# Whitening stage: tokens kept by column modulo seven, moments by whole image pairs, and 31 unread products between the steps of the matrix chain

## What was changed

`XR` holds a pair's tokens by column modulo seven, then row, then window column; the relay writes it with 15 instructions for a pair in place of 25. The weights of the last products are then 112 neighbouring columns instead of every seventh. The moments go by whole pairs: seven transposes of the next pair stand ahead of 28 passes of this one, with two buffers of a whole pair each (in the memory of `qexp`) and two pairs of banks; the first pair's transposes stand ahead of the block's last `fc2`. In the chain `busy(k)` issues k products of 392 columns (one pass each, fp32r) into bank 7, which nobody reads: 31 in all.

```diff
-        tsb = [sb(f"tsb{i}", [TILE, 4, 2, CH + 1]) for i in range(2)]
+        tsb = [qexp[i][0:TILE].rearrange("p a n -> p (a n)")[:, 0:TILES * 2 * (CH + 1)]
+               .rearrange("p (t w c) -> p t w c", t=TILES, w=2) for i in range(2)]
...
-                dst = XR[:, bass.ds(b * 2 * TOK, 2 * TOK)].rearrange("p (y q) -> p y q", q=SIDE)
+                dst = XR[:, bass.ds(b * 2 * TOK, 2 * TOK)].rearrange("p (c y j) -> p j y c", c=WS, j=WROW)
+                far = WS - SHIFT
...
                     for r0, rn, y0 in rows:
-                        for j in range(WROW):
-                            cols = ((0, WS, WS * j + SHIFT),) if j < WROW - 1 else \
-                                ((0, WS - SHIFT, WS * j + SHIFT), (WS - SHIFT, SHIFT, 0))
-                            for c0, cn, q0 in cols:
-                                last = nc.gpsimd.tensor_tensor(
-                                    dst[:, y0:y0 + rn, q0:q0 + cn], src[:, i, j, r0:r0 + rn, c0:c0 + cn],
...
+                        for j0, jn, c0, cn, jd, cd in ((0, WROW, 0, far, 0, SHIFT),
+                                                       (0, WROW - 1, far, SHIFT, 1, 0),
+                                                       (WROW - 1, 1, far, SHIFT, 0, 0)):
+                            last = nc.gpsimd.tensor_tensor(
+                                dst[:, jd:jd + jn, y0:y0 + rn, cd:cd + cn],
+                                src[:, i, j0:j0 + jn, r0:r0 + rn, c0:c0 + cn],
...
                 if blk:
+                    for i in range(2):
+                        nc.gpsimd.memset(tsb[i][:, :, :, CH:CH + 1], 1.0).then_inc(s_ones, 1)
                     pool.wait_ge(w_dve, WSTEP["shift"])
...
-                    n = 2 * b + part
-                    act.wait_ge(tt_ready, n + 1)
-                    if n >= 2:
-                        act.wait_ge(cov_ready, n - 1)
-                    nc.scalar.activation(tsb[part][:, 0:tn, :, 0:CH],
-                                         PS[4 + part][0:TILE, 0:tn * 128].rearrange("p (t w c) -> p t w c", w=2, c=CH),
-                                         ACT.Copy)\
+                    if b >= 2 and part == 0:
+                        act.wait_ge(cov_ready, b - 1)
+                    act.wait_ge(tt_ready, 2 * b + part + 1)
+                    nc.scalar.activation(tsb[b % 2][:, t0:t0 + tn, :, 0:CH],
+                                         PS[2 * (b % 2) + part][0:TILE, 0:tn * 128]
+                                         .rearrange("p (t w c) -> p t w c", w=2, c=CH), ACT.Copy)\
                         .then_inc(tt_done, 1)
...
+            def transposes(b):
+                pe.wait_ge(relay_done, PAIRS + b + 1)
+                if b >= 2:
+                    pe.wait_ge(tt_done, 2 * b - 2)
+                for part, (t0, tn) in enumerate(WGROUPS):
+                    for t in range(tn):
+                        c0 = (b * TILES + t0 + t) * TILE
+                        last = nc.tensor.transpose(PS[2 * (b % 2) + part][0:TILE, t * 128:(t + 1) * 128],
+                                                   XR[:, c0:c0 + TILE], ident[:, :])
+                    last.then_inc(tt_ready, 1)
+
+            def moments(b):
+                pe.wait_ge(tt_done, 2 * b + 2)
+                if b < 2:
+                    pe.wait_ge(s_ones, 2)
+                for t in range(TILES):
+                    for w in range(2):
+                        last = mm(PS[7][CH * w:CH * w + CH, 0:CH + 1], tsb[b % 2][:, t, w, 0:CH], tsb[b % 2][:, t, w, :],
+                                  b == 0 and t == 0, b == PAIRS - 1 and t == TILES - 1)
+                last.then_inc(cov_ready, 1)
...
+                else:
+                    pe.wait_ge(gelu_done, 2 * (base + HALVES) - 1)
+                    transposes(0)
                 fc2(HALVES - 1)
...
-            pe.wait_ge(mres_done, 2 * HALVES)
             for b in range(PAIRS):
...
+                if b + 1 < PAIRS:
+                    transposes(b + 1)
+                moments(b)
+
+            def busy(k):
+                for _ in range(k):
+                    mm(PS[7][:, 0:TOK], centre_r[:, :], xh[:, :])
 
             pe.wait_ge(w_dve, WSTEP["fold2"])
             mm(PS[0][:, 0:CH + 1], dup[:, :], fold2[:, :]).then_inc(w_pe, 1)
+            busy(1)
             pe.wait_ge(w_dve, WSTEP["mom"])
             mm(PS[1][0:1, 0:128], mom[:, CH:CH + 1], ident[:, :]).then_inc(w_pe, 1)
+            busy(2)
             pe.wait_ge(w_dve, WSTEP["rows"])
             mm(PS[2][:, 0:CH], wrow[:, 0:128], wrow[:, 128:128 + CH]).then_inc(w_pe, 1)
+            busy(4)
             pe.wait_ge(w_dve, WSTEP["diag"])
             mm(PS[3][:, 0:1], gsum[:, :], wcol[:, DIAG:DIAG + 1]).then_inc(w_pe, 1)
+            busy(3)
             for i in range(1, WH_ITER):
                 pe.wait_ge(w_dve, WSTEP[f"p{i - 1}"])
                 mm(PS[4][:, 0:256], psig[:, 0, :], psig[:, :, :].rearrange("p a c -> p (a c)")).then_inc(w_pe, 1)
+                busy(2)
                 pe.wait_ge(w_dve, WSTEP[f"prod{i}"])
                 mm(PS[5][:, 0:128], prod[:, 0, :], prod[:, 1, :]).then_inc(w_pe, 1)
+                busy(1 if i < WH_ITER - 1 else 2)
...
                     for t in range(tn):
-                        tile = XR[:, b * IMG_TOK:(b + 1) * IMG_TOK].rearrange("p (n t) -> p n t", t=TILES)[:, :, t0 + t]
-                        last = mm(PS[n % 4][0:TILE, 128 * t:128 * (t + 1)], tile, wfin[:, :])
+                        c0 = (b * TILES + t0 + t) * TILE
+                        last = mm(PS[n % 4][0:TILE, 128 * t:128 * (t + 1)], XR[:, c0:c0 + TILE], wfin[:, :])
                     last.then_inc(o_ready, 1)
```

More of the change, by code:

```diff
@@ L235, in build @@
         relay_done = sem("relay_done")
-        tt_ready, tt_done, cov_ready = sem("tt_ready"), sem("tt_done"), sem("cov_ready")
+        tt_ready, tt_done, cov_ready, s_ones = sem("tt_ready"), sem("tt_done"), sem("cov_ready"), sem("s_ones")
         w_pe, w_dve, w_pool = sem("w_pe"), sem("w_dve"), sem("w_pool")
@@ L390, in pool_relay @@
                     rows = ((0, WS, WS * i + SHIFT),) if i < WROW - 1 else \
-                        ((0, WS - SHIFT, WS * i + SHIFT), (WS - SHIFT, SHIFT, 0))
+                        ((0, far, WS * i + SHIFT), (far, SHIFT, 0))
                     for r0, rn, y0 in rows:
-                        for j in range(WROW):
-                            cols = ((0, WS, WS * j + SHIFT),) if j < WROW - 1 else \
-                                ((0, WS - SHIFT, WS * j + SHIFT), (WS - SHIFT, SHIFT, 0))
-                            for c0, cn, q0 in cols:
-                                last = nc.gpsimd.tensor_tensor(
-                                    dst[:, y0:y0 + rn, q0:q0 + cn], src[:, i, j, r0:r0 + rn, c0:c0 + cn],
-                                    wcol[:, SHIFTC:SHIFTC + 1].rearrange("p (a b) -> p a b", a=1)
-                                    .to_broadcast([128, rn, cn]), ALU.subtract)
+                        for j0, jn, c0, cn, jd, cd in ((0, WROW, 0, far, 0, SHIFT),
[4 more added lines that the diff above has]
+                                src[:, i, j0:j0 + jn, r0:r0 + rn, c0:c0 + cn],
+                                wcol[:, SHIFTC:SHIFTC + 1].rearrange("p (a b c) -> p a b c", a=1, b=1)
+                                .to_broadcast([128, jn, rn, cn]), ALU.subtract)
                 last.then_inc(relay_done, 1)
@@ L411, in _ @@
             nc.gpsimd.memset(ones1[:, :], 1.0)
-            for i in range(2):
-                nc.gpsimd.memset(tsb[i][:, :, :, CH:CH + 1], 1.0)
             nc.gpsimd.memset(epsc[:, :], LN_EPS).then_inc(s_zero, 1)
@@ L1035, in _ @@
             N = float(IMAGES * IMG_TOK)
-            dve.wait_ge(cov_ready, 2 * PAIRS)
+            dve.wait_ge(cov_ready, PAIRS)
             wdone(nc.vector.tensor_copy(fold2[:, :], PS[7][:, 0:CH + 1]), "fold2")
@@ L1527, in _ @@
                     start(1)
[L1530 to L1537, removed]
-            pe.wait_ge(mres_done, 2 * HALVES)
-            for b in range(PAIRS):
[L1541 to L1553, removed]
+            for b in range(PAIRS):
+                if b + 1 < PAIRS:
[4 more added lines that the diff above has]
+                    mm(PS[7][:, 0:TOK], centre_r[:, :], xh[:, :])
             pe.wait_ge(w_dve, WSTEP["fold2"])
             mm(PS[0][:, 0:CH + 1], dup[:, :], fold2[:, :]).then_inc(w_pe, 1)
+            busy(1)
             pe.wait_ge(w_dve, WSTEP["mom"])
             mm(PS[1][0:1, 0:128], mom[:, CH:CH + 1], ident[:, :]).then_inc(w_pe, 1)
+            busy(2)
             pe.wait_ge(w_dve, WSTEP["rows"])
             mm(PS[2][:, 0:CH], wrow[:, 0:128], wrow[:, 128:128 + CH]).then_inc(w_pe, 1)
+            busy(4)
             pe.wait_ge(w_dve, WSTEP["diag"])
             mm(PS[3][:, 0:1], gsum[:, :], wcol[:, DIAG:DIAG + 1]).then_inc(w_pe, 1)
+            busy(3)
             for i in range(1, WH_ITER):
```

## The computation

```python
xt = jnp.transpose(x, (3, 0, 1, 2)).reshape(C, N)
mu = jnp.mean(xt, axis=1, keepdims=True)
f = xt - mu
fg = f.reshape(g, m, N)                       # 4 groups of 16 channels
cov = jnp.einsum('gmn,gkn->gmk', fg, fg) / (jnp.float32(N) - 1.0)
eye = jnp.eye(m, dtype=x.dtype)
cov = (1.0 - EPS) * cov + EPS * eye
trace = jnp.trace(cov, axis1=1, axis2=2)[:, None, None]
sigma = cov / trace
P = jnp.broadcast_to(eye, (g, m, m))
for _ in range(5):
    P = (3.0 * P - P @ P @ P @ sigma) / 2.0
wm = P / jnp.sqrt(trace)
f_hat = jnp.einsum('gmk,gkn->gmn', wm, fg).reshape(C, B, H, W)
out = gamma * jnp.transpose(f_hat, (1, 2, 3, 0)) + beta
```

## The kernel as it stood

| | |
|---|---|
| time, median of 3 | 735.86 us (730.49 to 735.93) |
| profiled execution | 736.83 us, its span 735.0 us |
| granted TensorE clock, mean of the span | 0.953 |
| busy: PE, PEld, VectorE, ScalarE, GpSimd | 92%, 55%, 70%, 49%, 29% |
| first transpose of the last part starts | 669.82 us |
| VectorE copies the sums (`fold2`) | 687.58 us |
| first product with `wfin` starts | 706.51 us |
| last eviction of the output starts | 731.17 us |
| the 16 stores | 196 KB each, 2.4 us from issue to landing (median) |
| GpSimd relay of the second block (L397) | 200 instructions, 55.3 us, 312 ns mean for 49 columns |
| GpSimd relay of the first block (L379) | 192 instructions, 44.6 us |

### Profiler output for the unedited kernel

The page is one execution under the profiler, slowest core; times in us unless marked ns, Lnnn a source line. Parts: engine busy times, 40 slices in busy tenths (PEclk is TensorE's granted clock), DMA queues, the critical chain, the costliest instruction groups (busy, mean ns, idle before and its releaser), DMA issues.

```text
span 735.0 us, 28099 instructions
## 1 busy us (share of the span) xinstructions
PE 677.9 (92%) x12090; PEld 403.0 (55%) x12090; DVE 515.6 (70%) x910; ACT 359.5 (49%) x629; POOL 213.7 (29%) x505
## 2 busy tenths in 40 slices
PE   4789999999999998899789999999999969999787
PEld 3456666666656654344356666666665533435467
DVE  3838887888888475799657888788887646881233
ACT  2356555455545547476255455545554555754200
POOL 5000221123212112476501223212311215995000
PEclk9569999999999999999889999999999999999759
DMA  7321211122112111000011122112212110000014
GB/s 197 79 59 43 70 56 54 51 81 64 50 54 79 62 30 48 1 1 1 23 41 56 52 72 67 56 53 71 72 50 66 58 40 12 2 1 2 1 39 136
DMA packets 47632, 37.64 MB, mean 51 GB/s; under 512 B 28564, under 2 KB 47124, under 8 KB 47508
## 3 DMA queue, kind: packets, MB, share of 16 engines
q1 hardware_dynamic: 41744, 33.09, 15.0%
q10 hardware_dynamic: 5764, 2.74, 1.4%
HBM read 18.15 MB, written 4.01 MB: 30 GB/s over the span
## 4 chain that ended last, share of the span: by engine, by line
PE 77%; DVE 8%; ACT 7%; issue 4%; DMA 2%; SPq 1%; POOL 0%; ACTq 0%; DVEq 0%; POOLq 0%
PE psum L1092 75%; ACT pt L548 5%; DVE nmax L856 2%; PE psum L1548 1%; PE psum L1322 1%; DMA XW<-x_dram 1%; DMA kexp<-ksb 1%; DVE XW L990 1%; ACT XW L495 1%; DVE lt L836 0%; DVE lt L839 0%; DVE lt L840 0%; DVE ly L841 0%; SPq L307 0%; DVE lt L834 0%
## 5 line engine op out<-in xcount | busy, mean ns | idle before, releaser
L856 DVE TENSOR_REDUCE nmax<-psum 113x16 f32<-113x784 f32 x128 | 118.8, 970 | 87.3 <-PE psum L1092 87.2
L437 POOL TENSOR_TENSOR att<-osb,rec 128x392 f32<-128x392 f32 x64 | 72.5, 1133 | 357.4 <-DMA rec<-dens 356.8
L548 ACT ACTIVATE pt<-psum 113x784 f32<-113x784 f32 x128 | 98.6, 824 | 90.0 <-PE psum L1092 90.0
L1092 PE MATMUL psum<-bt,rows_r 117*113 117x392 f32 x256 | 77.0, 404 | 3.5 <-DVE nmax L856 1.2
L1092 PE MATMUL psum<-kexp,qsb 32*49 32x196 f32 x2048 | 62.4, 346 | 2.7 <-DMA kexp<-ksb 1.9
L1092 PE MATMUL psum<-pt,vbd 113*32 113x49 f32 x4096 | 59.5, 209 | 4.5 <-ACT osb L555 4.0
L1092 PEld LDWEIGHTS psum<-pt,vbd 113*32 113x32 f32 x4096 | 50.6, 110 | 16.1 <-issue 14.9
L1092 PE MATMUL psum<-qexp,ksb 32*49 32x196 f32 x2048 | 58.2, 333 | 0.0
L507 ACT ACTIVATE lv<-psum,epsc 128x392 f32<-128x392 f32 x30 | 17.6, 587 | 82.6 <-PE psum L1092 82.6
L397 POOL TENSOR_TENSOR XW<-XW,wcol 128x49 f32<-128x49 f32 (+5 forms) x200 | 55.3, 312 | 7.6 <-DVE XW L990 7.4
L1092 PEld LDWEIGHTS psum<-bt,rows_r 117*113 117x113 f32 x256 | 40.7, 178 | 28.3 <-ACT pt L548 11.8
(11 more groups left out here) (186 smaller groups left out, 1153.1 us busy)
## 6 DMA issues: line engine op xcount, KB each, us to landing
rec<-dens SPq DMA_DIRECT2D x64, 196.0 KB
kexp<-ksb SPq DMA_DIRECT2D x128, 49.0 KB
qexp<-qsb SPq DMA_DIRECT2D x128, 49.0 KB, 2.4
XW<-x_dram SPq DMA_DIRECT2D x14, 196.0 KB, 4.3
out_dram<-XW SPq DMA_DIRECT2D x14, 196.0 KB, 2.4
dpk<-osb ACTq DMA_DIRECT2D x64, 12.2 KB
dens<-rpk SPq DMA_DIRECT2D x64, 12.2 KB, 1.8
conb<-c_all_dram ACTq DMA_DIRECT2D x1, 760.0 KB, 7.3
```

Of the source, the lines that this page charges most:

```text
L437: nc.gpsimd.tensor_tensor(att[:, 4 * part:4 * part + 4, :], osb[part][:, :].rearrange("p (a n) -> p a n", a=4), rec[part][:, :].rearrange( ...
L548: nc.scalar.activation(pt[grp][:, b:b + 2, :], SC[0:KROWS, b:b + 2, 0:BANK], ACT.Exp)\
L856: nc.vector.tensor_reduce(nmax[:, b:b + 2, grp, :], SC[0:KROWS, b:b + 2, 0:BANK].rearrange("p a (k m) -> p a k m", m=NTOK), AX.X, ALU.max, ...
L1092: return nc.tensor.matmul(o, a, b, start=start, stop=stop, **k)
```

## On the chip

Change in run time: -2.6%.

| | before | after |
|---|---|---|
| time, median | 734.77 us (5 runs, 730.49 to 735.93) | 715.59 us (5 runs, 712.68 to 717.28) |
| ratio, with its 95% interval | | 0.9744 [0.9704, 0.9785] |
| span of the profiled execution | 735.0 us | 715.4 us |
| granted clock, mean of the span | 0.953 | 0.979 |

A forecast was written before the change was run, and what follows sets the result against it. From 669.8 us to the end the prediction took waits on TensorE and between it and VectorE as the bound. Savings of 4 + 4.5 + 11 = 19.5 us gave about 716 us, 8 times in 10 between 710 and 724.

The forecast's parts named there:

- Last stage: From first product with wfin to the end: contiguous weights make two passes 0.22 us instead of 0.41; 11 us saved.
- just keeping up: Stores in the last stage: expected to just keep pace while it takes about 17 us instead of 28.5.
- the strided stage seemed free of the clock: Last stage before: 21 passes fill 4 us at either clock, so the strided load sets 0.2 us a pass.
- Moments: Stage before the matrix chain: two changes of kind a pair, not four, 2.4 us; earlier first transposes 1.8; together about 4 us.
- Matrix chain: 687.6 to 706.5 us: full clock shortens two products an iteration by about 0.6 and 0.4 us; about 4.5 us saved.
- a start-up that stays: Matrix chain: part of each product that full clock doesn't shorten, as only half of its streaming is lost; no size given.
- The clock: Matrix chain: unread products, about 0.16 us each, fit into the gaps and keep the clock full; about 4.5 us depends on it.
- the forecast's other case: Clock falls all the same: the chain stays, the last stage streams slowly at first; about 724 us.
- The way to a slower kernel: GpSimd's writes 112 columns apart make a pair 12 us instead of 6.9; about 741 us; slower by over 1%: 0.03.

## Review

### Why the prediction was right

The forecast was 716 us with a range of 710 to 724, and 715.59 us was measured. **The main cause is the step of the weights' columns in the last stage.** With every seventh column as weights the 112 passes take about 0.20 us each; with 112 neighbouring columns and the clock full they take 0.11. Putting the strided read back, alone, made the last stage 27.8 us in place of 17.7, with the clock full for all but 3.4 us of it; taking the new layout alone into the kernel before cut that stage from 28.5 to 20.3 us and the kernel to 723.1 us, a ratio of 0.9862 [0.9812, 0.9912].

The Trainium skill, "SBUF — State Buffer", section "Door 1: The DMA port swizzle", says that SBUF is read in lines of 16 bytes and that each access that crosses to a new line pays for it. With fp32 tokens seven columns apart (28 bytes), every access is on a line of its own, and at full clock the traces agree: 0.20 us a pass against 0.11. Only steps of one and of seven columns were run, so that the lines are the reason is not shown. In the Trainium skill, "TensorE: Matmul & The Clock Gate", section "LDWEIGHTS (loading the stationary operand)", a load of weights takes its columns divided by 1.2, in ns; by that, 112 columns are an estimated 93 ns. The contiguous pass of 0.11 us leaves room for such a load; the strided pass takes 0.20 us at full clock with the loading busy throughout, twice the estimate, and there the measurement decides.

Term by term:

- **Last stage, forecast 11 us, measured 10.8.** A pass was taken from the transposes, which read 112 neighbouring columns too and cost 0.11 us for one more. Measured, the 14 passes of a pair take 1.53 us (from eviction to eviction), 0.11 us each, and 4 us hold 39 instead of 21. Some 10.1 us are the step's; 0.6 us are the two bias products', which open the stage and now run at full clock. The stage was put at about 17 us, which is 11.5 below 28.5, and took 17.7. The stores "just keeping up" held as well: the end comes 3.8 us after the last eviction in place of 3.3.
- **Why the strided stage seemed free of the clock.** The forecast read 21 passes in 4 us at both clocks as proof that the load sets the pace. At 2.4 GHz that is so. At 1.2 GHz it didn't follow: with contiguous weights a pass takes 0.20 us there too, so that row says nothing of the load. The conclusion is carried by the row at 2.4 GHz beside the transposes' 0.11 us; that a strided pass takes the same at either clock is a coincidence of two costs.
- **Moments, forecast about 4 us, measured 4.35.** Counting what is paid at each change between transposes and products gave 1.87 us for a pair; 1.88 was measured, and eight times 0.29 are 2.3 us. Moving the first pair's transposes and copy ahead of the last fc2 was to save 1.8 us of waiting: TensorE stood idle for 20.71 - 18.89 = 1.82 us of the stage before and for 0.04 after. Together that is 4.1 us; the last 0.25 are not accounted for. With the old order put back, alone, the stage took its 20.7 us again; no run takes the two pieces apart.
- **Matrix chain, forecast 4.5 us, measured 3.8.** This is the term that was mis-sized. The two products of an iteration, 1.24 and 0.81 us at 1.2 GHz, were halved to 0.6 and 0.4 us; at 2.4 GHz they take 0.71 and 0.50. The forecast named a start-up that stays and gave it no price: from these rows it is an estimated 2 x 0.71 - 1.24 = 0.18 us of the one and 2 x 0.50 - 0.81 = 0.19 us of the other. Eight products at 0.1 us are 0.8 us, about what is missing (4.5 - 3.8).
- **The clock.** The forecast made the chain's gain hang on the unread products (23, not 31) holding the clock. They do: without them it fell to 1.2 GHz some 3.5 us into the chain, the chain took 18.7 us and not 15.2, and the last stage 20.1 and not 17.7; 3.5 + 2.4 = 5.9 us in all, where the forecast's other case had 8. Of these 8 the chain had 4.5, too much by the same start-up, which leaves about 3.5 for the last stage; there the clock was back after 5.3 us, and 2.4 us were lost. One unread product took about 0.18 us and not 0.16 (two in a row 0.62 us, four 0.98), and they did fit into the gaps. But the hold isn't sure, see below.
- **The way to a slower kernel** didn't come about: the relay's scattered writes take GpSimd 41.4 / 8 = 5.2 us for a pair in place of 6.9, far from 12.
- **Luck.** That the middle was hit within half a microsecond is luck. The chain was put 0.7 us too dear and the moments 0.35 too cheap, and 0.7 us between the two profiled executions had been gained ahead of the moments, which is no part of the change. Single executions of the changed kernel lie anywhere from 712.5 to 718.5 us, and in a later set of executions its median stood 15.8 us below the kernel before (716.92 against 732.69), not 19.

The three parts lean on each other. The unread products are worth 4.4 us with strided weights and 5.9 with contiguous ones; the layout is worth 8.2 us without the products and 10.1 with them. The strided passes get nothing from a faster clock (0.20 us at either), and at the low clock a contiguous pass takes 0.20 us as well, so the new layout pays where the clock is full.

Not settled: why the clock held through the chain in some executions and not in others with the same instructions. How busy TensorE was just before doesn't tell them apart: with the strided weights put back it was busy for 1.53 and then 1.13 us in two stretches of 2 us, one behind the other, and the clock held, and with the old order of the moments for 1.52 and 1.14 us in the same place and it fell.

### What to carry to other kernels

When PE and PEld are both busy all the time, count the passes in a window and hold them against another group that loads the same shape: here the transposes, which load tiles of 112 columns as weights too, gave the price of a contiguous load in the old trace. Choose the layout for the engine that reads a tile most dearly, here as stationary weights, and let the copy that has to be made anyway write it. A faster clock and a cheaper load are worth measuring together, since either hides the other.

### What the runs showed of the hardware

- Weights at a step of seven fp32 columns cost 0.20 us a pass of 128 columns at 2.4 and at 1.2 GHz; neighbouring ones 0.11 us at 2.4 GHz, and 0.20 at 1.2.
- The same 23 unread products didn't hold the clock in every execution. In the profiled execution of the changed kernel it stayed at 1.00 through chain and last stage. In a second one it fell near 682 us, after 2 us in which PE was busy for 1.22, and was back by 686; that cost the chain 0.7 us. With the moments in the old order it fell near 692 us, after 2 us with PE busy for 1.14, and cost the chain 2.0 us. With strided weights, in the changed kernel and in the kernel before, it held through the chain and fell in the last stage, 1.2 and 1.7 us after its start, for about 3.4 us. These rows show the first of them, the second execution of the changed kernel:

```profile
680.00:682.00 2.00, 1.22 (x7) 0.90 (x8) 1.38 (x5) 0.00 (x0) 0.00 (x0) 1.00 0.00 0
682.00:684.00 2.00, 2.00 (x7) 1.44 (x6) 0.84 (x4) 0.00 (x0) 0.57 (x1) 0.50 0.00 0
684.00:686.00 2.00, 1.80 (x6) 1.00 (x5) 0.69 (x2) 0.00 (x0) 0.00 (x0) 0.65 0.00 0
686.00:688.00 2.00, 1.70 (x7) 1.09 (x7) 0.49 (x3) 0.00 (x0) 0.00 (x0) 1.00 0.00 0
```

- GpSimd's relay with a destination step of 112 fp32 columns for neighbouring source columns was cheaper as a whole, 41.4 us against 55.3: 112 elements took 557 ns, against 383 ns for 49 with the old, raster destination (the 312 ns in the table of the profile before are the mean of six shapes). It was not cheaper in every shape: 21 elements took 400 ns against 303.
